# Norm of the last FFN on VectorE: two whole-unit operations with two tensor operands in place of four with pointer scalars, and a new order of VectorE's turn

## The chip, the cores and the metric

One Trainium2 chip, 8 cores, one program on all of them with different data. The metric is the device time of the slowest core in microseconds, as the median of several executions. The cores exchange nothing: four pairs of cores share four videos of eight frames, and the two of a pair take half of the frames each.

## The reference, cut to what matters

The input is 32 frames of 56 x 56 positions with 96 channels. Two layers follow each other; each has a convolution part and a feed-forward part (FFN), both with a residual. The change touches the last part only:

```python
# layer 1, second half: t is the frames as tokens of 96 channels
t = t + _L1_ffn_ref(_ln_t(t), L1_ffn_W1, L1_ffn_b1, L1_ffn_W2, L1_ffn_b2)

def _ln_t(v, eps=1e-5):
    m = jnp.mean(v, axis=-1, keepdims=True)
    s = jnp.var(v, axis=-1, keepdims=True)
    return (v - m) / jnp.sqrt(s + eps)

def _L1_ffn_ref(x, W1, b1, W2, b2):      # q_mul rounds to fp8 (e5m2), q_acc to fp16
    def _qlinear(x, W, b):
        y = q_acc(jnp.einsum('bsk,nk->bsn', q_mul(x), q_mul(W)))
        return q_acc(y + q_mul(b))
    h = jax.nn.relu(_qlinear(x, W1, b1))  # 96 -> 384
    return _qlinear(h, W2, b2)            # 384 -> 96
```

## The kernel before

A core keeps its whole half video in SBUF, in `spat`: 112 positions (two rows of the image) on the partitions, and for each of 28 row pairs 4 frames of 96 channels. The work goes in stages: A (first norm and projections), B (depthwise convolutions of the first layer as banded matmuls), C together with the first FFN, G (convolution of the second layer), and last the second FFN (l = 1). A stage begins when the one before it has ended.

**The last FFN** goes over 29 units (`UNITS`): 27 units of 4 frames and two of 2 frames. A unit takes these steps, each with its engine:

- `bn_f` (VectorE, L297): two bn_stats instructions over 2 frames each, into `stats`.
- `sd_f` (ScalarE, L306) and `rstd_f` (VectorE, L311): standard deviation and its reciprocal, in `st_rstd`.
- `norm_f` (VectorE, L1142): (x - mean) * rstd, rounded to fp8, into `f_x8`; one tensor_scalar for each frame, with the mean and rstd as pointer scalars (one number for each partition).
- `tr_f` (TensorE, L671) and `xT_f` (ScalarE, L890): transposed, into `f_xT`.
- `hid` (TensorE, L679) and `h16` (ScalarE, L898): the hidden layer, rounded to fp16.
- `relu` (VectorE, L1124): bias and ReLU, three tensor_scalar of 128x448 fp16.
- `h8`: rounded to fp8; on ScalarE (L906) for even units, on VectorE (L1133) for odd ones.
- `y` (TensorE, L688), `y16` (ScalarE, L912), `yb` (VectorE, L1148: the bias, a tensor_tensor with both inputs in SBUF).
- `res` (GpSimd, L1301): the residual, a tensor_tensor of 112x384 with both inputs in SBUF. It starts when `yb` of its unit has ended, and is GpSimd's only work in this stage. SyncE then stores the unit.

Each engine has its own list of turns: in turn k it does each step for the unit that is written beside it, and semaphores tie the engines together. VectorE's turn in the last FFN is

```python
            def turn(k, c):
                f = layer(1, c)
                f(rstd_f, k + 3)
                f(relu, k - 3)
                c(norm_f, k + 2)
                f(yb, k - 6)
                f(bn_f, k + 5)
                f(h8, k - 3)
            turns(UNITS, 5, 6, turn)
```

so k runs from -5 to 34; `norm_f` stands in turns -2 to 26, `yb` in turns 6 to 34, and `h8` (units 1, 3, ... 27) in turns 4, 6, ... 30. In the first FFN the norm is done by GpSimd, with two whole-unit operations (`norm_centre` L315, `norm_scale` L319) and a buffer `f_xn` of four units between them; in the last FFN `f_xn` isn't used before the change.

Of the kernel before, what the change touches and what calls it, by code (L numbers as in the profile page):

```python
# [18 lines left out]
ALU = mybir.AluOpType  # L19
# [7 lines left out]
C = 96  # L27
# [38 lines left out]
DEPTH = 4  # L66


def metaformer(nc, x, strips, frame_taps, weights, ffn_weights_in, constants, out):
# [5 lines left out]
    def place(name, shape, dt):  # L75
        size = {F32: 4, F16: 2, FP8: 1}[dt]
        for d in shape[1:]:
            size *= d
        t = nc.alloc_sbuf_tensor_at(name, shape, dt, offset=cursor[0])
        cursor[0] += size + (-size) % 32  # L80
        return t
# [26 lines left out]
    st_rstd = place("st_rstd", [POS, 2 + DEPTH, T], F32)  # L108
# [53 lines left out]
    f_xn = place("f_xn", [POS, DEPTH, OWN, C], F32)  # L162
    f_x8 = place("f_x8", [POS, DEPTH, X8_COLS], FP8)
# [18 lines left out]
    with ExitStack() as ctx:  # L182
# [40 lines left out]
        nF = [Norm("f0", 2, DEPTH), Norm("f1", 2, DEPTH)]  # L223
# [76 lines left out]
        moment = lambda i, m, count: stats[:, i, 0:count // 2, :].rearrange("p i (g m) -> p (i g) m", m=3)[:, :, m]  # L300
        wide = lambda a, count: a.unsqueeze(2).to_broadcast([POS, count, C])
# [19 lines left out]
        x8_cols = lambda u: f_x8[:, u, 0:OWN * C].rearrange("p (t c) -> p t c", t=OWN)  # L321
# [5 lines left out]
        frames = lambda n: OWN if n < R - 1 else OWN // 2  # L327
        slabs_of = lambda n: slice(OWN * row_of(n) + OWN // 2 * (n - row_of(n)), OWN * row_of(n) + OWN // 2 * (n - row_of(n)) + frames(n))
        x_unit = lambda n: spat[:, slabs_of(n), 0:C]
# [16 lines left out]
        def turns(count, lead, tail, turn):  # L346

            for k in range(-lead, count + tail):
                turn(k, lambda op, n, *h: op(n, *h) if 0 <= n < count else None)
# [5 lines left out]
        def layer(l, step):  # L355

            return lambda op, n, *h: step(lambda *a: op(l, *a), n, *h)
# [609 lines left out]
        def _(dve):  # L967
# [45 lines left out]
            def turn(k, a):  # L1013
                a(rstd_a, k + 2)
                if k == -2:
                    centre_weights()
                a(s_out, k - 1)
                a(bn_a, k + 3)
                a(t_out, k - 1, 0)
                a(t_out, k - 1, 1)  # L1020
                if k == 10:
                    ffn_biases()
            turns(R, 2, 1, turn)
            after_A(dve)
            dve.wait_ge(s_tmix_in, 16 * T)
# [61 lines left out]
            def turn(k, b):  # L1087
# [8 lines left out]
                b(out_t, k - 2)  # L1096
                b(out_s, k)
            turns(PAIRS, 3, 2, turn)
            mean_rows()
            after_B(dve)  # L1100
# [31 lines left out]
                        dve.wait_ge(sF[l].y_mm, n - 1)  # L1132
                    nc.vector.tensor_copy(h8_slot(n), h16_slot(l, n), saturate=False).then_inc(sF[l].h8[n % 2], 1)  # L1133

            def norm_f(n):

                i = nF[1].slot + n % DEPTH
                dve.wait_ge(nF[1].rstd, n + 1)
                if n - DEPTH + 1 > 0:
                    dve.wait_ge(sF[1].tr, n - DEPTH + 1)  # L1140
                for j in range(frames(n)):
                    op = nc.vector.tensor_scalar(f_x8[:, n % DEPTH, C * j:C * j + C], x_unit(n)[:, j, :], moment(i, 1, frames(n))[:, j:j + 1], st_rstd[:, i, j:j + 1],  # L1142
                                                 ALU.subtract, ALU.mult, saturate=False)
                op.then_inc(nF[1].normed, 1)

            def yb(l, n):
                dve.wait_ge(sF[l].y16, n + 1)
# [19 lines left out]
            def turn(k, u):  # L1167
# [9 lines left out]
                f(bn_f, k - 1)  # L1177
                c(q_mod, k)
            turns(UNITS, 0, 9, turn)
            after_C(dve)  # L1180

# [21 lines left out]
            def turn(k, c):  # L1203
                f = layer(1, c)
                f(rstd_f, k + 3)
                f(relu, k - 3)
                c(norm_f, k + 2)
                f(yb, k - 6)
                f(bn_f, k + 5)
                f(h8, k - 3)  # L1210
            turns(UNITS, 5, 6, turn)

        @block.gpsimd
# [196 lines left out]
```

## Time and profile before

| what | value |
|---|---|
| median of 3 runs | 644.85 us (644.45 to 645.11) |
| the profiled execution's own time | 643.42 us |
| its span on the slowest core (core 1) | 641.5 us (the cores: 637.5 to 641.5) |
| mean granted TensorE clock of core 1 | 0.922 |
| busy over the span: PE, PEld, VectorE (DVE), ScalarE (ACT), GpSimd (POOL) | 584.0, 501.1, 539.9, 455.4, 335.5 us |
| share of the chain that ended last: DVE f_x L1142 | 4% |

The span is the time from a core's first to its last instruction in one profiled execution. The busy times are sums over stages with different limits, so they don't say which engine bounds the last FFN; the rows of that stage do. The last bn_stats-to-store part of the program begins at about 542 us of the span, when stage G has ended.

### The profile page before, as it was taken

What the parts mean: (1) busy time and instruction counts of PE and PEld (TensorE: products, weight loads), DVE (VectorE), ACT (ScalarE), POOL (GpSimd) and SP (SyncE); (2) the same over time, 40 slices, a digit from 0 to 9 for tenths busy, and PEclk for the clock granted to TensorE, in tenths of its full rate; (3) what the DMA queues carried; (4) which work ended last, traced back from release to release, by engine and by line L of the source; (5) the groups of instructions that cost most, each with busy time, mean ns of one, the idle gap of its engine ahead of it and who ended that gap; (6) DMA issues with size and microseconds to landing.
All of it is one profiled execution on the core that took longest, in us unless ns stands there. A gap on an engine that the chain in (4) does not pass through costs nothing. (4 is left out here: it accounts for less than half of the span.)

```text
span 641.5 us, 14941 instructions; the slowest of 8 cores (637.5 to 641.5 us)
## 1 busy us (share of the span) xinstructions
PE 584.0 (91%) x5048; PEld 501.1 (78%) x5048; DVE 539.9 (84%) x1435; ACT 455.4 (71%) x906; POOL 335.5 (52%) x411
## 2 busy tenths in 40 slices
PE   5999999999999999999999999999879996777775
PEld 4888888898888888888878878778669995344453
DVE  4767776469999999999978999999965667999997
ACT  3666566688888888888638888878842322798896
POOL 5333334145565555555524788788874763032235
PEclk9999999999999999999999999999959998576555
DMA  8655637337756466544028422222006992012223
GB/s 221 179 155 168 187 99 202 120 90 183 182 161 161 128 161 160 130 128 122 2 65 225 120 71 72 70 69 73 20 1 172 259 234 59 2 45 55 55 55 98
DMA packets 37065, 76.32 MB, mean 119 GB/s; under 512 B 16474, under 2 KB 25114, under 8 KB 36798
## 3 DMA queue, kind: packets, MB, share of 16 engines
q1 hardware_dynamic: 36990, 75.36, 43.9%
q8 instruction: 42, 0.69, 0.5%
q14 instruction: 33, 0.27, 0.2%
HBM read 65.71 MB, written 15.23 MB: 126 GB/s over the span
## 5 line engine op out<-in xcount | busy, mean ns | idle before, releaser
L1301 POOL TENSOR_TENSOR spat<-spat,f_y 112x384 f32<-112x384 f32 (+1 forms) x58 | 59.8, 1032 | 91.7 <-DVE f_y L1148 91.7
L1245 POOL TENSOR_TENSOR p1t<-g1t,tgate 64x392 f32<-64x392 f32 x48 | 48.6, 1013 | 78.4 <-DVE acct L1073 72.6
L688 PEld LDWEIGHTS ps<-w2q,f_h 128*128 128x128 fp8e5 x672 | 43.1, 116 | 51.1 <-issue 32.1
L319 POOL TENSOR_TENSOR a_x<-a_x,st_rstd 112x768 f32<-112x768 f32 x28 | 41.1, 1469 | 64.6 <-DVE st_rstd L311 64.5
L688 PE MATMUL ps<-w2q,f_h 128*128 128x96 fp8e5 x672 | 50.1, 240 | 22.0 <-ACT f_y L912 18.9
L306 ACT ACTIVATE st_rstd<-stats,cols 112x4 f32<-112x4 f32 (+2 forms) x115 | 34.5, 300 | 43.1 <-DVE stats L297 42.6
L614 PE MATMUL ps<-g1s,b_w 112*112 112x108 f32 (+1 forms) x576 | 64.4, 261 | 0.3 <-DVE spat L1062 0.3
L614 PEld LDWEIGHTS ps<-g1s,b_w 112*112 112x112 f32 x576 | 63.6, 178 | 0.6 <-issue 0.6
L898 ACT ACTIVATE f_h<-ps 128x1344 f16<-128x1344 f32 (+1 forms) x49 | 60.9, 1243 | 0.1
L679 PE MATMUL ps<-f_xT,w1q 96*128 96x448 fp8e5 (+1 forms) x174 | 55.1, 438 | 4.2 <-ACT f_h L898 2.0
L614 PE MATMUL ps<-g_x,g_w 112*112 112x108 f32 (+1 forms) x576 | 57.7, 262 | 0.2
L1124 DVE TENSOR_SCALAR f_h<-f_h,b1q 128x448 f16<-128x448 f16 (+1 forms) x147 | 57.4, 443 | 0.5 <-ACT f_h L898 0.4
L614 PEld LDWEIGHTS ps<-g_x,g_w 112*112 112x112 f32 x576 | 57.1, 178 | 0.8 <-issue 0.8
L560 PEld LDWEIGHTS ps<-w_all,a_xB 97*128 97x128 f32 x392 | 48.1, 192 | 11.3 <-issue 11.3
L297 DVE BATCH_NORM_STATS2 stats<-spat 112x6 f32<-112x192 f32 x168 | 51.6, 347 | 2.9 <-POOL spat L1301 2.7
L1079 DVE TENSOR_TENSOR second<-acct,ps 64x196 f32<-64x196 f32 x96 | 49.5, 516 | 0.7
L1255 POOL TENSOR_TENSOR p2t<-g2t,tgate 64x392 f32<-64x392 f32 x48 | 48.6, 1013 | 0.0
L950 ACT ACTIVATE ps<-ps,cols,gate_in 112x448 f32<-112x448 f32 x24 | 16.7, 697 | 44.7 <-PE ps L614 44.7
L560 PE MATMUL ps<-w_all,a_xB 97*128 97x99 f32 x392 | 47.6, 273 | 0.0
L1031 DVE TENSOR_TENSOR b_wt<-tmix,consts 128x512 f32<-128x512 f32 x48 | 33.6, 702 | 14.8 <-PE ps L606 14.7
L831 ACT ACTIVATE b_tx<-second 128x392 f32<-128x392 f32 x48 | 44.5, 926 | 0.0
L997 DVE COPY second<-ps 128x396 f32<-128x396 f32 (+1 forms) x56 | 29.1, 520 | 16.7 <-PE ps L560 13.8
(123 smaller groups left out, 1636.5 us busy)
## 6 DMA issues: line engine op xcount, KB each, us to landing
b_w<-strip_copies SPq DMA_DIRECT2D x24, 593.2 KB, 6.1
g_w<-strip_copies SPq DMA_DIRECT2D x24, 593.2 KB, 6.8
b_w<-strip_copies SPq DMA_DIRECT2D x24, 397.2 KB, 6.2
a_x<-in_x SPq DMA_DIRECT2D x28, 336.0 KB, 3.6
q_scratch<-a_q SPq DMA_DIRECT2D x28, 168.0 KB, 2.8
c_q<-q_scratch SPq DMA_DIRECT2D x28, 168.0 KB, 2.3
c_x<-in_x SPq DMA_DIRECT2D x28, 168.0 KB, 2.3
y<-spat SPq DMA_DIRECT2D x27, 168.0 KB, 2.8
```

What stands on the lines that cost most here:

```text
L297: op = nc.vector.bn_stats(stats[:, s.slot + n % s.depth, i, :], src[:, 2 * i:2 * i + 2, :].rearrange("p t c -> p c t"))
L560: mm = nc.tensor.matmul(ps[:, A_T[h], CG * (b - lo):CG * (b - lo) + CG], a_xB[:, n % 2, TP * b:TP * b + TP], wft[:, :], start=True, stop=True)
L614: mm = nc.tensor.matmul(o[:, lo:hi], w[:, POS * (1 - off):POS * (2 - off)], rhs[:, lo + off * OWN:hi + off * OWN], start=(i == 0), stop=(i ...
L679: mm = nc.tensor.matmul(ps[:, f_bank(l, n) + m, 0:POS * frames(n)], w1q[l][:, 128 * m:128 * m + 128], f_xT[:, n % DEPTH, 0:POS * frames(n) ...
L688: mm = nc.tensor.matmul(ps[:, F_Y, C * j:C * j + C], f_h8[:, n % 2, HALF * m + POS * j:HALF * m + POS * j + 128], w2q[l][:, m, :], start=( ...
L831: nc.scalar.activation(b_tx[:, p % 2], t_block_cols(p, TP), ACT.Copy).then_inc(b_tx_in, 1)
L898: nc.scalar.activation(h16_slot(l, n), ps[:, f_bank(l, n):f_bank(l, n) + HB, 0:POS * frames(n)], ACT.Copy).then_inc(sF[l].h16, 1)
L1079: op = nc.vector.tensor_tensor(temp[0:OWNP, :, 2 * p + g], acct[0:OWNP, p % 2, g], ps[OWNP * g:OWNP * g + OWNP, B_TM[p % 3], 0:NT], ALU.add)
L1124: op = nc.vector.tensor_scalar(h16_slot(l, n)[:, m, :], h16_slot(l, n)[:, m, :], b1q[l][:, m:m + 1], 0.0, ALU.add, ALU.max)
L1245: nc.gpsimd.tensor_tensor(p1t[0:OWNP, p % 2], g1t[0:OWNP, p % 2], both(tgate[0:OWNP, 0]), ALU.mult).then_inc(b_p1t, 1)
L1255: nc.gpsimd.tensor_tensor(p2t[0:OWNP, p % 2], g2t[0:OWNP, p % 2], both(tgate[0:OWNP, 1]), ALU.mult).then_inc(b_p2t, 1)
L1301: nc.gpsimd.tensor_tensor(x_unit(n), x_unit(n), f_y[:, n % DEPTH, 0:frames(n)], ALU.add).then_inc(sF[l].out, 1)
```

## The change

`norm_f` becomes two steps. `norm_f_centre` subtracts the mean from a whole unit (up to 112x384, fp32) into `f_xn`; its second operand is a view of `stats` in which each frame's mean is repeated 96 times. `norm_f_scale` multiplies `f_xn` by rstd, repeated in the same way, and writes fp8 into `f_x8`. Each is one tensor_tensor. Centring is done for unit k + 3 and scaling for unit k + 2, so that a unit's two steps lie a turn apart. In the turn `h8` moves up to stand right behind `relu`, then come `yb`, the scaling, the centring, and `bn_f` last.

```diff
-            def norm_f(n):
+            def norm_f_centre(n):
 
                 i = nF[1].slot + n % DEPTH
+                dve.wait_ge(nF[1].stats, n + 1)
+                if n - DEPTH + 1 > 0:
+                    dve.wait_ge(nF[1].normed, n - DEPTH + 1)
+                nc.vector.tensor_tensor(f_xn[:, n % DEPTH, 0:frames(n)], x_unit(n), wide(moment(i, 1, frames(n)), frames(n)), ALU.subtract).then_inc(nF[1].centred, 1)
+
+            def norm_f_scale(n):
+
+                i = nF[1].slot + n % DEPTH
+                dve.wait_ge(nF[1].centred, n + 1)
                 dve.wait_ge(nF[1].rstd, n + 1)
                 if n - DEPTH + 1 > 0:
                     dve.wait_ge(sF[1].tr, n - DEPTH + 1)
-                for j in range(frames(n)):
-                    op = nc.vector.tensor_scalar(f_x8[:, n % DEPTH, C * j:C * j + C], x_unit(n)[:, j, :], moment(i, 1, frames(n))[:, j:j + 1], st_rstd[:, i, j:j + 1],
-                                                 ALU.subtract, ALU.mult, saturate=False)
-                op.then_inc(nF[1].normed, 1)
+                nc.vector.tensor_tensor(x8_cols(n % DEPTH)[:, 0:frames(n)], f_xn[:, n % DEPTH, 0:frames(n)], wide(st_rstd[:, i, 0:frames(n)], frames(n)), ALU.mult,
+                                        saturate=False).then_inc(nF[1].normed, 1)
...
                 f(rstd_f, k + 3)
                 f(relu, k - 3)
-                c(norm_f, k + 2)
+                f(h8, k - 3)
                 f(yb, k - 6)
+                c(norm_f_scale, k + 2)
+                c(norm_f_centre, k + 3)
                 f(bn_f, k + 5)
-                f(h8, k - 3)
```

VectorE, a turn with `h8` in the middle of the last FFN, before (f_x_97 is `f_x8`, f_h_99 and f_h_100 are `f_h16` and `f_h8`; behind "waits" stand the semaphores):

```order
L311 RECIPROCAL st_rstd<-st_rstd 112x4 [waits f1_sd]
L1124 TENSOR_SCALAR f_h_99<-f_h_99,b1q_63 128x448 [waits f1_hidden_fp16]
L1124 TENSOR_SCALAR f_h_99<-f_h_99,b1q_63 128x448 x2
L1142 TENSOR_SCALAR f_x_97<-spat,stats,st_rstd 112x96 [waits f1_transposed,f1_rstd]
L1142 TENSOR_SCALAR f_x_97<-spat,stats,st_rstd 112x96 x3
L1148 TENSOR_TENSOR f_y<-f_y,b2q_65 112x384 [waits f1_y_fp16]
L297 BN_STATS stats<-spat 112x6 [waits f1_normed]
L1133 CAST f_h_100<-f_h_99 128x1344 [waits f1_y_mm,f1_relu]
```

The same turn now (lines from L1141 on are those of the changed file: L1141 is the centring, L1150 the scaling, L1155 `yb`):

```order
L311 RECIPROCAL st_rstd<-st_rstd 112x4 [waits f1_sd]
L1124 TENSOR_SCALAR f_h_99<-f_h_99,b1q_63 128x448 [waits f1_hidden_fp16]
L1124 TENSOR_SCALAR f_h_99<-f_h_99,b1q_63 128x448 x2
L1133 CAST f_h_100<-f_h_99 128x1344 [waits f1_y_mm,f1_relu]
L1155 TENSOR_TENSOR f_y<-f_y,b2q_65 112x384 [waits f1_y_fp16]
L1150 TENSOR_TENSOR f_x_97<-f_xn,st_rstd 112x384 [waits f1_transposed,f1_rstd,f1_centred]
L1141 TENSOR_TENSOR f_xn<-spat,stats 112x384 [waits f1_normed,f1_stats]
L297 BN_STATS stats<-spat 112x6 [waits f1_normed]
```

Behind `yb`, whose end releases GpSimd's `res`, bn_stats came first and now the scaling and the centring do. `h8` waits for `f1_relu`, which the instruction right ahead of it now raises.

VectorE, turns 25 to 27 before, where the last norms lie:

```order
L1124 TENSOR_SCALAR f_h_99<-f_h_99,b1q_63 128x448 x3
L1142 TENSOR_SCALAR f_x_97<-spat,stats,st_rstd 112x96 x2
L1148 TENSOR_TENSOR f_y<-f_y,b2q_65 112x384
L1124 TENSOR_SCALAR f_h_third<-f_h_third,b1q_63 128x448 x3
L1142 TENSOR_SCALAR f_x_97<-spat,stats,st_rstd 112x96 x2
L1148 TENSOR_TENSOR f_y<-f_y,b2q_65 112x384
L1133 CAST f_h_100<-f_h_third 128x1344
L1124 TENSOR_SCALAR f_h_99<-f_h_99,b1q_63 128x448 x3
```

The same turns now:

```order
L1124 TENSOR_SCALAR f_h_99<-f_h_99,b1q_63 128x448 x3
L1155 TENSOR_TENSOR f_y<-f_y,b2q_65 112x384
L1150 TENSOR_TENSOR f_x_97<-f_xn,st_rstd 112x192
L1141 TENSOR_TENSOR f_xn<-spat,stats 112x192
L1124 TENSOR_SCALAR f_h_third<-f_h_third,b1q_63 128x448 x3
L1133 CAST f_h_100<-f_h_third 128x1344
L1155 TENSOR_TENSOR f_y<-f_y,b2q_65 112x384
L1150 TENSOR_TENSOR f_x_97<-f_xn,st_rstd 112x192
L1124 TENSOR_SCALAR f_h_99<-f_h_99,b1q_63 128x448 x3
```

The last centring is in turn 25 and the last scaling in turn 26; from turn 27 on `relu` follows `yb` directly, as before. No other engine's list changes.

## Rows read from the trace of the kernel before

**Rows 1.** The head of the page: span and instructions.
```profile
span 641.5 us, 14941 instructions; the slowest of 8 cores (637.5 to 641.5 us)
```

**Rows 2.** Busy time by stretch, core 1: the middle of the last FFN.
```profile
core 1: us, PE busy (x) PEld busy (x) DVE busy (x) ACT busy (x) POOL busy (x), PEclk, DMA share, GB/s
563.20:615.30 52.10, 37.80 (x307) 23.09 (x305) 52.10 (x186) 46.61 (x74) 14.99 (x17) 0.63 0.22 54
```

**Rows 3.** Timeline of VectorE, two turns: start, duration (us), engine, line, operation.
```profile
582.10 1.22 DVE L1133 CAST f_h<-f_h 128x1344 fp8e5<-128x1344 f16 x1
583.24 0.16 DVE L311 RECIPROCAL st_rstd<-st_rstd 112x4 f32<-112x4 f32 x1
583.33 0.79 DVE L1124 TENSOR_SCALAR f_h<-f_h,b1q 128x448 f16<-128x448 f16 x3
584.04 1.04 DVE L1142 TENSOR_SCALAR f_x<-spat,stats,st_rstd 112x96 fp8e5<-112x96 f32 x4
585.00 0.35 DVE L1148 TENSOR_TENSOR f_y<-f_y,b2q 112x384 f16<-112x384 f16 x1
585.26 0.61 DVE L297 BATCH_NORM_STATS2 stats<-spat 112x6 f32<-112x192 f32 x2
585.80 0.15 DVE L311 RECIPROCAL st_rstd<-st_rstd 112x4 f32<-112x4 f32 x1
585.88 1.05 DVE L1124 TENSOR_SCALAR f_h_third<-f_h_third,b1q 128x448 f16<-128x448 f16 x3
...
588.61 1.23 DVE L1133 CAST f_h<-f_h_third 128x1344 fp8e5<-128x1344 f16 x1
```

**Rows 4.** Timeline of GpSimd in those two turns.
```profile
585.42 0.88 POOL L1301 TENSOR_TENSOR spat<-spat,f_y 112x384 f32<-112x384 f32 x1 [2.82 <-DVE f_y L1148]
```

**Rows 5.** Timeline of VectorE and GpSimd, turns 24 and 25.
```profile
620.30 0.35 DVE L1148 TENSOR_TENSOR f_y<-f_y,b2q 112x384 f16<-112x384 f16 x1
620.57 0.85 DVE L1133 CAST f_h<-f_h 128x1344 fp8e5<-128x1344 f16 x1
621.41 1.38 DVE L1124 TENSOR_SCALAR f_h<-f_h,b1q 128x448 f16<-128x448 f16 x3
...
620.73 1.44 POOL L1301 TENSOR_TENSOR spat<-spat,f_y 112x384 f32<-112x384 f32 x1 [1.93 <-DVE f_y L1148]
```

**Rows 6.** Timeline of VectorE: `relu` of turn 7.
```profile
563.21 1.38 DVE L1124 TENSOR_SCALAR f_h<-f_h,b1q 128x448 f16<-128x448 f16 x3
```

**Rows 7.** Timeline of VectorE and GpSimd, turn 26.
```profile
623.45 0.82 DVE L1124 TENSOR_SCALAR f_h_third<-f_h_third,b1q 128x448 f16<-128x448 f16 x3
624.19 1.13 DVE L1142 TENSOR_SCALAR f_x<-spat,stats,st_rstd 112x96 fp8e5<-112x96 f32 x2
...
623.61 1.40 POOL L1301 TENSOR_TENSOR spat<-spat,f_y 112x384 f32<-112x384 f32 x1 [1.45 <-DVE f_y L1148]
```

**Rows 8.** By line: engine, operation, count, duration in ns (min/median/max), first and last start.
```profile
L1073 DVE TENSOR_TENSOR acct<-p1t,p2t x48: 547/552/1285, 137.7 to 322.8; 64x392 f32<-64x392 f32 x48
L1165 DVE TENSOR_TENSOR spat<-ps,c_x x28: 532/559/560, 330.6 to 459.8; 112x384 f32<-112x384 f32 x28
L340 DVE TENSOR_TENSOR g_x<-second,d_mr x3: 928/942/945, 479.7 to 481.4; 112x448 f32<-112x448 f32 x3
```

**Rows 9.** Timeline of VectorE, first FFN: bn_stats right behind its input's writer.
```profile
330.55 0.56 DVE L1165 TENSOR_TENSOR spat<-ps,c_x 112x384 f32<-112x384 f32 x1 [1.12 <-PE ps L730]
331.15 0.62 DVE L297 BATCH_NORM_STATS2 stats<-spat 112x6 f32<-112x192 f32 x2
```

**Rows 10.** Timeline, stage B: tensor_tensor pairs of VectorE, with and without GpSimd.
```profile
204.87 0.69 DVE L1031 TENSOR_TENSOR b_wt<-tmix,consts 128x512 f32<-128x512 f32 x1 [0.22 <-PE ps L606]
205.48 0.51 DVE L1052 TENSOR_TENSOR p1s<-g1s,sgate 112x224 f32<-112x224 f32 x1
...
205.24 0.50 POOL L334 TENSOR_TENSOR b_w<-b_w,consts 112x80 f32<-112x80 f32 x1 [0.66 <-DMA b_w<-strip_copies]
...
269.42 0.38 DVE L1052 TENSOR_TENSOR p1s<-g1s,sgate 112x224 f32<-112x224 f32 x1
```

**Rows 11.** Timeline, first FFN: `h8` of VectorE behind `yb`, and GpSimd.
```profile
435.68 0.85 DVE L1133 CAST f_h<-f_h 128x1344 fp8e5<-128x1344 f16 x1
...
435.52 1.70 POOL L319 TENSOR_TENSOR second<-spat,st_rstd 112x384 f32<-112x384 f32 x1 [0.42 <-PE ps L706]
```

## The prediction

> **What bounds the kernel now.** I read the page's head first: a span of 641.5 us [rows 1]. The profiled execution took 643.42 us, 1.43 us less than the median of 644.85, so I work out a difference against 643.42 and add it to the median. A measurement of this kernel can tell a change from none from about 0.2% on, 1.3 us.
>
> Then the busy times of the last FFN's middle [rows 2]: of 52.10 us VectorE is busy 52.10, ScalarE 46.61, TensorE 37.80, at a granted clock of 0.63, between its two levels of 1.2 and 2.4 GHz. Here VectorE bounds, and what it gains or loses is time until another engine takes over.
>
> Last the timelines [rows 3, 4], for a turn's pieces from start to next start. Two turns, from one `h8` to the next, take 588.61 - 582.10 = 6.51 us, 3.26 each. Pieces: reciprocal 0.09, `relu` 0.71 (583.33 to 584.04), norm 0.96 (584.04 to 585.00), `yb` 0.27, bn_stats 0.53. Three instructions of the same kind take more at other places: `relu` from 585.88 takes 1.05, not 0.79, and `h8` takes 1.22, where it takes 0.85 in [rows 5]. GpSimd's `res` explains it [rows 4]: it runs from 585.42 to 586.30, and the stretched instruction ends its wait when `res` ends. So VectorE and GpSimd exclude each other for some instructions: `relu`, `h8`, the norm [rows 7], and a tensor_tensor with two inputs in SBUF [rows 10]. bn_stats runs on beside GpSimd: it takes 0.61 for two with `res` beside it [rows 3], and 0.62 with GpSimd idle [rows 9].
>
> **The change part by part.**
>
> *The norm's own price.* Out: four tensor_scalar at 0.24 from start to start, 0.96 a turn [rows 3]. In: two fp32 tensor_tensor of 384 elements. None of that shape with two SBUF inputs is in the trace; the nearest is one of 392 elements at 0.552, and one of 384 with PSUM at 0.559 [rows 8]. I take 0.55. An instruction starts about 0.08 before the end of the one ahead (620.57 against 620.65 in [rows 5]), so two cost 2 x 0.47 = 0.94: 0.02 less a turn, 29 turns, **-0.6 us**. The dear end is the one strided tensor_tensor, 0.942 for 448 elements [rows 8], or 0.80 for 384; were the centring priced so, 0.25 more a turn, +7.3 us in all. I don't take it, since that one gathers single channels from far apart and the centring reads whole frames.
>
> By the Trainium skill (VectorE: DVE Perf Modes, "The TRN2 errata — SBUF-src ops pay a fixed extra latency per instruction") an instruction costs 58 cycles and its elements, which a one-source operation gets through two at a time and a fp32 tensor_tensor one at a time: an estimate of 4 x 0.11 = 0.44 us before and 2 x 0.46 = 0.92 now, +0.48 a turn or +13.9 us instead of my -0.6. The 0.24 us steps of the norm [rows 3] don't agree with its first half, so the rows decide.
>
> *`h8` right behind `relu`.* It now waits for a semaphore that the instruction just ahead raises. Such a pair is the bn_stats that waits for L1165 [rows 9]: it starts at 331.15, 0.04 behind the writer's end (331.11), not 0.08 ahead of it: 0.12 lost. Twelve turns (4, 6, ... 26): **+1.4 us**. Bounds: nothing, and twice as much.
>
> *The collisions that go.* From `relu` of turn 7 at 563.21 [rows 6] to that of turn 26 at 623.45 [rows 7] pass 60.24 us in 19 turns. Without collisions they would take 19 x (0.09 + 0.71 + 0.96 + 0.27) = 38.6, bn_stats 15 x 0.53 + 2 x 0.27 = 8.5 and nine `h8` at 0.77 = 6.9: 54.0. So 6.2 us are VectorE's wait for `res`, 0.33 a turn. In turn 26 the norm waits too: 1.13 for two that take 0.24 + 0.32 = 0.56 at the pace of [rows 3]. In the new order `res` falls on the norm's pieces and is over before `relu` and `h8`: **-6.8 us**.
>
> *The collision that comes.* `yb` ends, and `res` starts 0.08 later. The next instruction has by then started; with `h8` as the next, `res` starts 0.16 behind it [rows 5], waits until it ends (621.42) and ends 0.74 after that (622.16). Now the scaling is the next: `res` waits for its end, 0.55 after its start. Who goes first then, `res` or the centring, which starts 0.08 before that end? In [rows 5] and [rows 7] `relu` and the norm start 0.01 and 0.08 before the end of the instruction ahead, find `res` waiting, and lose to it: 1.38 and 1.13 us. In [rows 10] the pair is of the new kind, two tensor_tensor with a semaphore between: GpSimd's L334 came at 205.24, waited for the end of L1031 (205.56), and the next tensor_tensor stretched from 0.38 to 0.51, ending 0.25 behind GpSimd. So I take it that `res` goes first and the centring waits for all of it. In times from the scaling's start: `res` ends at 0.55 + 0.74 = 1.29; the centring 0.55 - 0.13 = 0.42 later (its duration less what [rows 10] show: 0.38 against 0.25), at 1.71, where it would end at 0.47 + 0.55 = 1.02. That is 0.69 a turn. Turns with both `yb` and a centring are 6 to 25: 20 x 0.69 = **+13.8 us**. Bounds: 0 (the centring goes first) and 0.91 (`res` ahead of the scaling; below).
>
> *At no cost.* bn_stats comes some 2 us later in the turn than the norm did, but its reader on ScalarE has over a turn, and longer turns give it more; if that cover went, ScalarE's `sd_f` would be late first. SyncE, TensorE, ScalarE and GpSimd keep their lists; `res` is some 0.4 us later, and the stores behind it wait for nothing else. At the end `relu` of turn 27 follows `yb` closely, as before, and waits as before.
>
> **Sum**: -0.6 + 1.4 - 6.8 + 13.8 = +7.8 us: 651.2 against this execution, **652.6 us** against the median. A turn takes 3.6 us in place of 3.2, so ScalarE and TensorE, slack at 3.2, stay hidden.
>
> **The rivals.**
>
> *The centring keeps its place ahead of `res`* (faster). For it: three `relu` follow each other and hold GpSimd off until the last has ended; and in [rows 11] GpSimd came during `yb`, 0.16 before `h8` started, yet waited for all of `h8` (1.70 us). Then `res` runs beside bn_stats and ends with the reciprocal: the term of 13.8 is nought, the sum -6.0. Turns would be (54.0 + 1.1 - 0.4) / 19 = 2.88 us, below ScalarE's 46.61 / 16 = 2.91, so ScalarE stops the gain at 19 x (3.17 - 2.91) = 4.9: 640 us. Against it: the pairs of [rows 5, 7, 10], each with a semaphore between. It decides if fewer than about half of the 20 centrings wait. The Trainium skill (SBUF — State Buffer, "SBUF: two separate sides") says that whoever starts first gets the shared ports for the whole instruction, which would rule this rival out; [rows 11] show that it isn't always so.
>
> *The centring waits only in some turns*, as those with `h8` and those without have different timing: half of 13.8, sum +0.9, 645.7 us.
>
> *Dearer still*: `res` gets in ahead of the scaling too, which then waits 0.91 (`res` would end 1.31 after `yb`'s start, the scaling at 1.73 where it ends at 0.82): 20 x 0.22 = 4.4 more, 657.0 us. Against it: every `h8` that follows `yb` has won that race. Or the strided price for the centring: 660 us.
>
> *The change doesn't do what it says*: excluded, as the lists show the new instructions in the new order.
>
> **How the numbers follow.** The forecast has 0.68 (its own range 650 to 656, for the bounds of the `h8` term and a tensor_tensor between 0.54 and 0.60), the faster rival 0.15, the mixed one 0.07, the dearer ones 0.10. The mixed case's lower half counts as no change or faster. Slower: 0.68 + 0.10 and a little of the mixed case, 0.79; within 0.2%: 0.04; faster: 0.17. The range from 645.0 to 659.0 leaves out the faster rival and the far end of the dear ones, 0.20 together.
>
> **What would show it.** In the changed profile: the scaling at 0.55 us, the centring near 1.2 us in turns 6 to 25 and 0.55 in turns -3 to 5; `res` at about 1.28 us, not 0.88 (0.40 of wait for the scaling); `relu` at 0.79 for three in every turn to 26 and `h8` at 0.85; `h8` starting 0.04 behind `relu`'s end; two turns 7.3 us long. It is wrong if the centring takes 0.55 beside a `res` of 1.7 us (the faster rival), if the scaling is the long one (the dearer), or if ScalarE is busy throughout.

## The result and the profile after

The changed kernel takes 648.39 us (median of 20 executions), the one before, run beside it, 645.58 (20). The ratio is **1.0045, 95% interval 1.0025 to 1.0064**: slower by 2.9 us, with an interval of 1.6 to 4.1. The forecast was +7.8. Executions that fell in the chip's slower state are left out of every ratio.

The page after is that of core 6, whose extra length lies ahead of the last FFN; I read core 1 again, as before. The head of the page, then two rows of the view of all cores:

```profile
span 648.7 us, 14916 instructions; the slowest of 8 cores (640.9 to 648.7 us)
```
```profile
core 1: 643.8 us, clock 0.913
core 6: 648.7 us, clock 0.917
```

Single executions differ by more than the effect, so the last FFN is measured by itself: from the end of the last tensor_tensor of stage G on VectorE (542.35 us in core 1 before, 541.19 after) to the end of SyncE's last store instruction (L431). This length is 97.5 us before (median of eight cores; 97.1 to 97.8) and **99.8 us after** (99.6 to 100.5): +2.3 us. All lengths of "the FFN" below are meant so. To the end of the last `res` it is 96.9 us before and 99.2 after, +2.3 as well.

The timeline of VectorE, two turns of core 1, start and duration in us; it answers to [rows 3]:

```profile
585.36 0.84 DVE L1124 TENSOR_SCALAR f_h_third<-f_h_third,b1q 128x448 f16<-128x448 f16 x3
586.23 0.86 DVE L1133 CAST f_h<-f_h_third 128x1344 fp8e5<-128x1344 f16 x1
587.01 0.35 DVE L1155 TENSOR_TENSOR f_y<-f_y,b2q 112x384 f16<-112x384 f16 x1
587.27 0.55 DVE L1150 TENSOR_TENSOR f_x<-f_xn,st_rstd 112x384 fp8e5<-112x384 f32 x1
587.74 1.24 DVE L1141 TENSOR_TENSOR f_xn<-spat,stats 112x384 f32<-112x384 f32 x1
588.91 0.61 DVE L297 BATCH_NORM_STATS2 stats<-spat 112x6 f32<-112x192 f32 x2
589.44 0.15 DVE L311 RECIPROCAL st_rstd<-st_rstd 112x4 f32<-112x4 f32 x1
589.51 0.79 DVE L1124 TENSOR_SCALAR f_h<-f_h,b1q 128x448 f16<-128x448 f16 x3
590.23 0.35 DVE L1155 TENSOR_TENSOR f_y<-f_y,b2q 112x384 f16<-112x384 f16 x1
590.50 0.55 DVE L1150 TENSOR_TENSOR f_x<-f_xn,st_rstd 112x384 fp8e5<-112x384 f32 x1
590.96 0.55 DVE L1141 TENSOR_TENSOR f_xn<-spat,stats 112x384 f32<-112x384 f32 x1
591.43 0.61 DVE L297 BATCH_NORM_STATS2 stats<-spat 112x6 f32<-112x192 f32 x2
```

GpSimd in the same turns, `res` (L1309 now); it answers to [rows 4]:

```profile
587.44 1.13 POOL L1309 TENSOR_TENSOR spat<-spat,f_y 112x384 f32<-112x384 f32 x1 [1.86 <-DVE f_y L1155]
590.65 1.60 POOL L1309 TENSOR_TENSOR spat<-spat,f_y 112x384 f32<-112x384 f32 x1 [2.08 <-DVE f_y L1155]
```

`relu` and `h8` are as short as forecast in turns 7 to 26 (0.79 to 0.85 and 0.86, against up to 1.38 and 1.22 before), but for `relu` of turn 24, which takes 1.02. The centring shows two outcomes. In the turn with `h8` it takes 1.24, 0.69 more than alone, and `res` 1.13: `res` got in when the scaling ended at 587.82, and the centring ends at 588.98. In the turn without `h8` it takes 0.55, and `res` waited for it too: 1.60. Core 1 has nine turns of the first kind, all with `h8`, the last of them with a centring of 192 elements at 1.04, and the seven other cores have the same nine: 72 waits in 160 turns. They are the even turns 8 to 24. Turn 6 has `h8` too, but there `res` starts 0.51 us behind the scaling and not 0.16, and the centring keeps its place.

The timeline of VectorE around turn 26, where the rest went. The bracket is idle time and what ended it, here ScalarE's `h16`:

```profile
623.20 0.35 DVE L1141 TENSOR_TENSOR f_xn<-spat,stats 112x192 f32<-112x192 f32 x1
624.31 0.83 DVE L1124 TENSOR_SCALAR f_h_third<-f_h_third,b1q 128x448 f16<-128x448 f16 x3 [0.76 <-ACT f_h_third L898]
...
627.50 0.83 DVE L1124 TENSOR_SCALAR f_h<-f_h,b1q 128x448 f16<-128x448 f16 x3 [0.93 <-ACT f_h L898]
...
629.31 0.88 DVE L1124 TENSOR_SCALAR f_h<-f_h,b1q 128x448 f16<-128x448 f16 x3 [0.71 <-ACT f_h L898]
```

From this turn on VectorE stands idle ahead of `relu`: 3.5 us a core (median of eight cores), against 1.3 before, where turn 26 had no gap [rows 7]. `relu` of turn 26 starts at 83.1 us of the FFN, not 81.1, and 0.76 of these 2.0 are the gap ahead of it. Behind it the idle time costs little: from the start of this `relu` to the end of the FFN are 16.7 us, against 16.4 before.

### The profile page after: what moved, and what is told of

It reads as the page before. It is cut to its first block, busy times and chain, and to the rows that moved or that the text cites. A ratio compares the mean times of both kernels' runs of the same rounds, so it can differ in the third digit from the quotient of the medians.

```text
span 648.7 us, 14916 instructions; the slowest of 8 cores (640.9 to 648.7 us)
## 1 busy us (share of the span) xinstructions
PE 589.1 (91%) x5048; PEld 503.6 (78%) x5048; DVE 539.7 (83%) x1381; ACT 454.9 (70%) x906; POOL 338.7 (52%) x411
## 4 chain that ended last, share of the span: by engine, by line
PE 61%; DVE 20%; issue 8%; ACT 7%; DMA 1%; POOL 1%; SPq 0%; DVEq 0%; POOLq 0%; ACTq 0%
PE ps L614 14%; PE ps L560 7%; PE ps L606 5%; DVE f_h L1124 4%; DVE stats L297 4%; PE ps L597 4%; PE ps L551 3%; ACT b_tx L831 3%; PE ps L542 3%; PE ps L535 3%; PE ps L584 3%; PE ps L634 3%; PE ps L598 3%; PE ps L730 2%; PE ps L512 2%
## 5 line engine op out<-in xcount | busy, mean ns | idle before, releaser
L1309 POOL TENSOR_TENSOR spat<-spat,f_y 112x384 f32<-112x384 f32 (+1 forms) x58 | 65.5, 1131 | 91.5 <-DVE f_y L1155 91.5
L614 PE MATMUL ps<-g_x,g_w 112*112 112x108 f32 (+1 forms) x576 | 59.6, 263 | 1.8 <-issue 0.8
L679 PE MATMUL ps<-f_xT,w1q 96*128 96x448 fp8e5 (+1 forms) x174 | 56.6, 447 | 3.7 <-ACT f_xT L890 1.7
L1124 DVE TENSOR_SCALAR f_h<-f_h,b1q 128x448 f16<-128x448 f16 (+1 forms) x147 | 55.8, 432 | 2.2 <-ACT f_h L898 2.0
L950 ACT ACTIVATE ps<-ps,cols,gate_in 112x448 f32<-112x448 f32 x24 | 16.7, 697 | 47.8 <-PE ps L614 47.8
L997 DVE COPY second<-ps 128x396 f32<-128x396 f32 (+1 forms) x56 | 29.0, 520 | 16.4 <-PE ps L560 13.7
```

What stands on the lines that cost most here:

```text
L614: mm = nc.tensor.matmul(o[:, lo:hi], w[:, POS * (1 - off):POS * (2 - off)], rhs[:, lo + off * OWN:hi + off * OWN], start=(i == 0), stop=(i ...
L679: mm = nc.tensor.matmul(ps[:, f_bank(l, n) + m, 0:POS * frames(n)], w1q[l][:, 128 * m:128 * m + 128], f_xT[:, n % DEPTH, 0:POS * frames(n) ...
L1124: op = nc.vector.tensor_scalar(h16_slot(l, n)[:, m, :], h16_slot(l, n)[:, m, :], b1q[l][:, m:m + 1], 0.0, ALU.add, ALU.max)
L1309: nc.gpsimd.tensor_tensor(x_unit(n), x_unit(n), f_y[:, n % DEPTH, 0:frames(n)], ALU.add).then_inc(sF[l].out, 1)
```

## The experiments

Each kernel's turn is given by its diff. The table has the FFN of all (median of the eight cores of the profiled execution, and their range), the time of two turns (mean over turns 9 to 23), the centrings (in e8 the scalings) that `res` made wait, of 160 on eight cores, and the ratio to the kernel before, run beside it. The FFN is the sharper measure, though each comes from one execution. e7 and e8 have two executions each, and their ratios say little.

| kernel | FFN, us | two turns, us | waits of 160 | ratio |
|---|---|---|---|---|
| before | 97.5 (97.1 to 97.8) | 6.42 | - | 1 |
| changed | 99.8 (99.6 to 100.5) | 6.65 | 72 | 1.0045 [1.0025, 1.0064] |
| e1, order alone | 104.1 (103.5 to 104.5) | 7.09 | - | 1.0085 [1.0055, 1.0115] |
| e2, two operations alone | 97.0 (96.6 to 97.2) | 6.38 | - | 1.0008 [0.9982, 1.0033] |
| e3, `h8` a turn later | 95.8 (94.5 to 96.2) | 6.27 | 45 | 0.9996 [0.9963, 1.0030] |
| e4, bn_stats behind `yb` | 99.8 (99.5 to 100.3) | 6.72 | 16 | 1.0036 [1.0006, 1.0067] |
| e5, old norm, `relu` and bn_stats behind `yb` | 91.7 (91.5 to 91.8) | 5.87 | - | 0.9915 [0.9860, 0.9970] |
| e6, as e5 with two operations | 92.9 (92.9 to 93.2) | 6.04 | - | 0.9944 [0.9884, 1.0003] |
| e7, reciprocal ahead of `yb` | 102.0 (101.3 to 102.8) | 6.88 | 93 | 1.0127 [1.0031, 1.0223] |
| e8, as e3, centring first | 95.6 (92.6 to 98.3) | 6.33 | 41 | 0.9970 [0.9896, 1.0044] |
| e9, bn_stats a unit earlier | 99.4 (98.5 to 100.3) | 6.65 | 76 | 1.0001 [0.9963, 1.0039] |
| e10, centring ahead of `relu` | 94.7 (94.4 to 95.2) | 6.16 | - | 0.9965 [0.9929, 1.0002] |

### e1: the new order with the old norm

```diff
-                c(norm_f, k + 2)
+                f(h8, k - 3)
                 f(yb, k - 6)
+                c(norm_f, k + 2)
                 f(bn_f, k + 5)
-                f(h8, k - 3)
```

> The new order with the old norm of four tensor_scalar (relu, h8, yb, norm, bn_stats). Theory (a semaphore hands the ports to GpSimd): the first tensor_scalar starts before res asks and has no semaphore behind it, so the four stay together as three relu do, res (GpSimd's residual addition) ends 0.74 us behind the fourth, and relu of the next turn waits about 0.2 us: no 1.2 us operation; two turns take about 2 x 2.54 + 0.77 + 0.15 (h8 behind relu) + 2 x 0.2 = 6.4 us and the last FFN (97.5 us before, 99.9 with the change) about 97 to 98. Rival (GpSimd gets in at any boundary, without semaphore too): one tensor_scalar of the four takes about 1 us in some turns and two turns take up to 7.4 us, the FFN 100 or more.

The FFN is 104.1 us, 6.6 above the kernel before. The timeline of VectorE and GpSimd of e1:

```profile
586.31 0.35 DVE L1148 TENSOR_TENSOR f_y<-f_y,b2q 112x384 f16<-112x384 f16 x1
586.58 1.60 DVE L1142 TENSOR_SCALAR f_x<-spat,stats,st_rstd 112x96 fp8e5<-112x96 f32 x4
...
586.74 0.90 POOL L1301 TENSOR_TENSOR spat<-spat,f_y 112x384 f32<-112x384 f32 x1 [2.21 <-DVE f_y L1148]
```

Four tensor_scalar that take 1.04 alone [rows 3] take 1.60, and `res` is 0.90 long: it gets in after the first of the four, and the second waits. It does so in every turn from 7 to 26, on all cores, though no semaphore stands between these two. So a pair can be lost without a semaphore, and the semaphores in the pairs of [rows 5, 7, 10] were no ground for letting `res` win. The rival was right, with an FFN of over 100. The new order's cost comes with either form of the norm, and the old form pays more of it.

### e2: the two operations in the old order

```diff
                 f(relu, k - 3)
-                f(h8, k - 3)
-                f(yb, k - 6)
                 c(norm_f_scale, k + 2)
                 c(norm_f_centre, k + 3)
+                f(yb, k - 6)
                 f(bn_f, k + 5)
+                f(h8, k - 3)
```

> The two tensor_tensor in the old order (relu, scaling, centring, yb, bn_stats, h8). Theory (the operations cost the same as the four, and what the change costs is order and collisions): scaling and centring take 0.55 each everywhere, relu and h8 are stretched as before the change (1.05 and 1.22 us), two turns take 6.5 us, and the kernel is within 0.2% of before: FFN 97 to 98 us, with 0.4 us more at its head, as a centring now comes ahead of each bn_stats. Rival (the tensor_tensor themselves cost): FFN 99.5 us or more though the order is the old one.

97.0 us, 0.5 below the kernel before. The timeline of VectorE of e2:

```profile
582.54 0.55 DVE L1150 TENSOR_TENSOR f_x<-f_xn,st_rstd 112x384 fp8e5<-112x384 f32 x1
583.01 0.55 DVE L1141 TENSOR_TENSOR f_xn<-spat,stats 112x384 f32<-112x384 f32 x1
```

Scaling and centring take 0.55 each and start 0.47 apart. The 0.5 is made up of three parts: the first `relu` starts 0.4 later, as a centring now comes ahead of each bn_stats; from there to `relu` of turn 26 are 0.65 less, close to the 0.6 forecast for the norm's own price; and the end is 0.2 shorter. The whole time shows no difference (1.0008). `h8` takes 1.22 as before. So all that the change costs, but for the 0.4 at the head, is in the order.

### e3: `h8` taken out of the turn's pair

```diff
                 f(rstd_f, k + 3)
+                f(h8, k - 4)
                 f(relu, k - 3)
-                f(h8, k - 3)
```

> The change, but with h8 of a unit at the head of the next turn, ahead of relu (reciprocal, h8, relu, yb, scaling, centring, bn_stats), so that yb always follows relu and h8 needs no fresh semaphore. In the changed kernel the centring waits for res in the turns where h8 stands ahead of yb (1.24 us) and not in the others (0.55). Theory A (what runs ahead of yb decides the race): the centring takes 0.55 in all turns, res 1.60, two turns take 2 x 2.53 + 0.77 = 5.83 us, and the last FFN is 92 to 94 us, 4 us below before, where ScalarE (2.91 us a turn) becomes the bound. Theory B (the race is decided by the length of the turn or by chance of phase): some centrings still wait, each 0.69 us, up to 7.2 us a pair, FFN up to 101.

95.8 us, as in theory B: forty-five centrings wait, 115 keep their place, and here every `yb` comes behind a `relu`. All 45 lie in even turns, though `h8` now stands in the odd ones. The timeline of VectorE and GpSimd shows both outcomes:

```profile
582.52 0.55 DVE L1150 TENSOR_TENSOR f_x<-f_xn,st_rstd 112x384 fp8e5<-112x384 f32 x1
582.99 1.24 DVE L1141 TENSOR_TENSOR f_xn<-spat,stats 112x384 f32<-112x384 f32 x1
...
586.51 0.55 DVE L1150 TENSOR_TENSOR f_x<-f_xn,st_rstd 112x384 fp8e5<-112x384 f32 x1
586.98 0.55 DVE L1141 TENSOR_TENSOR f_xn<-spat,stats 112x384 f32<-112x384 f32 x1
...
582.68 1.13 POOL L1309 TENSOR_TENSOR spat<-spat,f_y 112x384 f32<-112x384 f32 x1 [0.97 <-DVE f_y L1155]
...
586.66 1.60 POOL L1309 TENSOR_TENSOR spat<-spat,f_y 112x384 f32<-112x384 f32 x1 [2.85 <-DVE f_y L1155]
```

The sum from the changed kernel fits: 27 fewer waits on eight cores are 27 x 0.69 / 8 = 2.3 us, the pair of `relu` and `h8` with its semaphore gives back 1.9 (below), and 99.8 - 4.2 = 95.6 against 95.8 measured.

### e4: bn_stats right behind `yb`

```diff
                 f(yb, k - 6)
+                f(bn_f, k + 5)
                 c(norm_f_scale, k + 2)
                 c(norm_f_centre, k + 3)
-                f(bn_f, k + 5)
```

> The change with bn_stats moved right behind yb (relu, h8, yb, bn_stats, scaling, centring), so that res runs beside bn_stats and the scaling, not the centring, meets its end. Theory: the scaling is stretched from 0.55 to about 0.95 in all turns, the centring 0.55, two turns take 6.0 + 2 x 0.4 = 6.8 us (6.69 with the change), but bn_stats ends 1 to 1.6 us earlier in the turn, so ScalarE is less late at the end and the last 18 us shrink by about 1 us: FFN 99 to 100.5. Rival (bn_stats' place has no effect at the end): FFN 101 or more, its excess spread over all turns.

99.8 us, as the theory had it. The timeline of VectorE and GpSimd of e4:

```profile
586.18 0.92 DVE L1150 TENSOR_TENSOR f_x<-f_xn,st_rstd 112x384 fp8e5<-112x384 f32 x1
...
585.81 0.88 POOL L1309 TENSOR_TENSOR spat<-spat,f_y 112x384 f32<-112x384 f32 x1 [2.03 <-DVE f_y L1155]
```

`res` starts during bn_stats, runs at once, and the scaling waits 0.38 in each of the turns 7 to 21; in turns 22 and 23, which have one bn_stats instruction and not two, it waits 0.64, and in turns 6 and 24 the centring waits (the 16 of the table). VectorE's idle time ahead of `relu` at the end is 0.5 us, not 3.5, and the first `relu` starts at 9.8 us of the FFN, not 10.3: both hang on where bn_stats stands. But from `relu` of turn 26 to the end are 16.6 us here too: `relu` of turns 27 and 28 waits for `res` (1.44 and 1.45 in core 1) where it came late before. What is gained at the head and ahead of turn 26 is paid for by the 0.38 of each turn.

### e5 and e6: `relu` and bn_stats behind `yb`

The order of e5, with the old norm, and of e6, with the two operations in its place:

```diff
+                f(yb, k - 6)
+                f(relu, k - 3)
+                f(bn_f, k + 5)
                 f(rstd_f, k + 3)
-                f(relu, k - 3)
                 c(norm_f, k + 2)
-                f(yb, k - 6)
-                f(bn_f, k + 5)
                 f(h8, k - 3)
```

> The old norm (four tensor_scalar) in a third order: yb, relu, bn_stats, reciprocal, norm, h8. Theory (three relu that follow yb keep GpSimd out until the third ends, as in turn 26 before the change, and bn_stats needs no shared port): res asks during the first relu, waits for the third (about 1.4 us long), runs beside bn_stats and the reciprocal, and only the first norm operation meets its end, with 0.05 to 0.15 us of wait a turn in place of 0.33. Two turns take about 6.1 us, the last FFN 93.5 to 95 us (97.5 before), the kernel 0.4 to 0.6% below before. Rival (which operation wins at a boundary is chance, whatever it is): some relu of 0.9 us appear in the middle of the FFN, two turns take 6.5 us or more, FFN 97 or more.

> The same third order with scaling and centring in place of the four: yb, relu, bn_stats, reciprocal, scaling, centring, h8. Theory (the two operations cost 0.02 to 0.03 us a turn less than the four, and nothing else when res is elsewhere): 0.3 to 0.7 us below the kernel with the old norm in this order, as in the old order (97.0 against 97.5), the scaling stretched by 0.05 to 0.15 us, the centring 0.55 throughout: FFN 93 to 94.5. Rival (two inputs in SBUF wait longer for res): the scaling at 0.8 us or more, FFN 96 or more.

**e5 beats both kernels**: 91.7 us, 5.8 below the kernel before, and 0.9915 [0.9860, 0.9970] of its whole time. The timeline of VectorE, then GpSimd, of e5:

```profile
580.58 0.35 DVE L1148 TENSOR_TENSOR f_y<-f_y,b2q 112x384 f16<-112x384 f16 x1
580.85 0.83 DVE L1124 TENSOR_SCALAR f_h<-f_h,b1q 128x448 f16<-128x448 f16 x3
581.58 0.62 DVE L297 BATCH_NORM_STATS2 stats<-spat 112x6 f32<-112x192 f32 x2
582.12 0.16 DVE L311 RECIPROCAL st_rstd<-st_rstd 112x4 f32<-112x4 f32 x1
582.19 1.02 DVE L1142 TENSOR_SCALAR f_x<-spat,stats,st_rstd 112x96 fp8e5<-112x96 f32 x4
...
585.68 0.85 DVE L1133 CAST f_h<-f_h_third 128x1344 fp8e5<-128x1344 f16 x1
...
581.01 1.40 POOL L1301 TENSOR_TENSOR spat<-spat,f_y 112x384 f32<-112x384 f32 x1 [1.92 <-DVE f_y L1148]
```

`res` waits for the third `relu`, whose end is 581.68, and then needs 0.73, which bn_stats and the reciprocal cover but for the last 0.2. In turns 7 to 21 nothing on VectorE is stretched; from turn 22 on, where bn_stats is short or missing, the norm is (1.26, 1.26 and 1.53 us in turns 22 to 24), and at the end `relu` of turns 28 to 31. Two turns take 5.87 us against 6.42: most of the 0.33 a turn that the forecast had for the collisions is what this order wins. I had expected 93.5 to 95 us, with 0.05 to 0.15 a turn lost at the norm, and there is none.

e6 is the slower of the two, 92.9, where two operations were expected to be the faster. Its timeline of VectorE shows the reason:

```profile
580.61 0.62 DVE L1150 TENSOR_TENSOR f_x<-f_xn,st_rstd 112x384 fp8e5<-112x384 f32 x1
```

In turns 7 to 21 the scaling meets the end of `res` and takes 0.62, not 0.55; next starts are 0.55 apart, not 0.47. That is 0.08 a turn, or 0.16 in two of the 0.17 by which two turns are longer (6.04 and 5.87). With hardly a collision left to avoid, the two operations bring nothing.

### e7 and e8: what decides the race

e7 puts the reciprocal between `h8` and `yb`; e8 is e3 with the centring ahead of the scaling.

```diff
-                f(rstd_f, k + 3)
                 f(relu, k - 3)
                 f(h8, k - 3)
+                f(rstd_f, k + 3)
                 f(yb, k - 6)
```

> The change with the reciprocal moved between h8 (or relu) and yb, so that yb follows the same small operation in every turn. In the changed kernel the centring waited for res in all 72 turns in which h8 stood ahead of yb and in none of the 80 others. Theory A (the operation right ahead of yb decides): all turns alike, either all centrings 0.55 us (two turns about 6.0 us, FFN about 95 to 96) or all 1.24 (two turns about 7.4, FFN about 104). Theory B (a matter of a few ns that differs from turn to turn): a mix, FFN between.

```diff
                 f(yb, k - 6)
-                c(norm_f_scale, k + 2)
                 c(norm_f_centre, k + 3)
+                c(norm_f_scale, k + 2)
```

> h8 at the head of the next turn as in the run in which 45 of 160 centrings waited, with centring ahead of scaling. Theory A (the race depends on operands or output type): the second operation, now the scaling to fp8, waits in all turns or in none: FFN about 94.5 or 101. Theory B (chance of a few ns at the boundary of two tensor_tensor of 0.55 us): again a part of the turns, some 20 to 40%: FFN 95 to 97.

The timeline of VectorE of e7, in a turn without `h8`, and then of e8:

```profile
598.83 0.16 DVE L311 RECIPROCAL st_rstd<-st_rstd 112x4 f32<-112x4 f32 x1
598.92 0.32 DVE L1155 TENSOR_TENSOR f_y<-f_y,b2q 112x384 f16<-112x384 f16 x1
...
599.63 1.23 DVE L1141 TENSOR_TENSOR f_xn<-spat,stats 112x384 f32<-112x384 f32 x1
```
```profile
580.59 1.24 DVE L1150 TENSOR_TENSOR f_x<-f_xn,st_rstd 112x384 fp8e5<-112x384 f32 x1
```

In e7 the instruction ahead of `yb` is the same in all turns, and still 93 centrings wait and 67 don't. In e8 the second of the pair is the scaling, and 41 scalings wait. So neither the instruction ahead of `yb` nor which of the two operations stands second decides. Nor does when `res` starts, by e3: it comes 0.151 to 0.161 us behind the scaling's start where the centring keeps its place, and 0.151 to 0.158 where it waits.

The FFN follows the count of waits: e7 has 21 more than the changed kernel, 1.8 us of its 2.2. It does so within one execution too: in e8 the core with one wait has an FFN of 92.6 us, the core with nine 98.3.

The waits aren't spread evenly. Of the 327 in the changed kernel, e3, e7, e8 and e9 (below), 302 lie in the even turns 8 to 24 (of 360 there) and 25 in odd ones (of 400). That holds in e3 and e8, where `h8` stands in the odd turns, as it does where it stands in the even ones.

### e9: bn_stats a unit earlier

```diff
-                f(bn_f, k + 5)
-            turns(UNITS, 5, 6, turn)
+                f(bn_f, k + 6)
+            turns(UNITS, 6, 6, turn)
```

> The changed kernel with one thing altered: in each turn bn_stats is done for unit k + 6, not k + 5, at the same place at the turn's end. Its duration and everything it collides with stay; only its reader on ScalarE, the standard deviation, gets its input a whole turn sooner. Theory 1 (bn_stats at the turn's end starts ScalarE's turn late, so that the fp16 hidden layer comes late): VectorE's idle time ahead of relu, 3.7 us in the changed kernel from turn 26 on, falls below 1 us, the last FFN goes from 99.8 to between 96.9 and 99.0 us, and the centring still waits in about 9 turns a core. Theory 2 (ScalarE has simply too much to do there, and the late statistics only take time that it would wait anyway): the idle time stays at 3 to 4 us and the FFN at 99.5 to 100.3.

The idle time ahead of `relu` from turn 26 on falls from 3.5 to 0.5 us, so bn_stats at the turn's end causes it. But the FFN only falls from 99.8 to 99.4, and the cores' ranges overlap: by that median the first theory has the cause and not the price. To the end of the last `res` the fall is clearer, from 99.2 (99.0 to 99.2) to 98.3 (97.9 to 98.6). And four of e9's cores have a tenth wait, in turn 7; the four with nine, as in the changed kernel, end their last `res` at 97.9 to 98.1, 1.1 to 1.3 below its 99.2. The timeline of VectorE of e9 says why it isn't the whole 3.0:

```profile
625.29 0.81 DVE L1124 TENSOR_SCALAR f_h_third<-f_h_third,b1q 128x448 f16<-128x448 f16 x3
626.13 1.42 DVE L1133 CAST f_h<-f_h_third 128x1344 fp8e5<-128x1344 f16 x1
...
628.01 1.45 DVE L1124 TENSOR_SCALAR f_h<-f_h,b1q 128x448 f16<-128x448 f16 x3
...
629.73 1.45 DVE L1124 TENSOR_SCALAR f_h<-f_h,b1q 128x448 f16<-128x448 f16 x3
```

`relu`, no longer late, comes while `res` runs and takes 1.45 where the changed kernel has 0.83 and 0.88 behind a gap. In the changed kernel waiting for ScalarE has there taken the place of waiting for GpSimd.

### e10: the centring away from `res`

```diff
                 f(rstd_f, k + 3)
+                c(norm_f_centre, k + 3)
                 f(relu, k - 3)
                 f(h8, k - 3)
                 f(yb, k - 6)
                 c(norm_f_scale, k + 2)
-                c(norm_f_centre, k + 3)
                 f(bn_f, k + 5)
```

> The changed kernel with the centring moved from behind the scaling to the place between the reciprocal and relu: reciprocal, centring (unit k + 3), relu, h8, yb, scaling, bn_stats. GpSimd's residual then waits for the scaling and runs beside bn_stats, and no instruction of VectorE stands where it could lose to it. Theory 1 (the waiting centring is what the new order costs, 9 turns a core at 0.69 us): the centring takes 0.55 us in all turns, the residual 1.1 to 1.2, and the last FFN goes from 99.8 to about 99.8 - 6.2 = 93.6 us (93.0 to 94.6; below 93 if the lateness of ScalarE shrinks too), 0.994 of the kernel before. Theory 2 (ScalarE bounds by then): the centring is free, but VectorE's idle time grows by as much and the FFN stays above 96 us. Theory 3 (the residual, once it waits, beats the reciprocal or the relu too): relu takes over 0.9 us in those turns, and the FFN stays near 99 us.

94.7 us, 5.1 below the changed kernel, just past the first theory's 93.0 to 94.6. The timeline of VectorE and GpSimd of e10:

```profile
589.16 0.55 DVE L1150 TENSOR_TENSOR f_x<-f_xn,st_rstd 112x384 fp8e5<-112x384 f32 x1
589.63 0.62 DVE L297 BATCH_NORM_STATS2 stats<-spat 112x6 f32<-112x192 f32 x2
590.17 0.16 DVE L311 RECIPROCAL st_rstd<-st_rstd 112x4 f32<-112x4 f32 x1
590.24 0.63 DVE L1141 TENSOR_TENSOR f_xn<-spat,stats 112x384 f32<-112x384 f32 x1
...
589.33 1.13 POOL L1309 TENSOR_TENSOR spat<-spat,f_y 112x384 f32<-112x384 f32 x1 [2.39 <-DVE f_y L1155]
```

`res` is 1.13 in turns 7 to 24 and ends here at 590.46, beside bn_stats, the reciprocal and the first 0.2 of the centring, which takes 0.63 in turns 8 to 22 (more in turns 23 to 25, where bn_stats is short or missing). Two turns lose 0.69 and gain 2 x 0.08: 0.53 of 6.69, over nine pairs 4.8 of the 5.1. So the waiting centring is shown as the largest cost of the new order, and its size by an edit of its own.

## Why the direction was right and the size wrong

The forecast was -0.6 + 1.4 - 6.8 + 13.8 = +7.8; the FFN is +2.3. The range, down to 645.0, held the measured 648.39 (its runs of the kernel before are 0.7 us above those that the forecast started from), but by its width: the forecast's own range of 650 to 656 didn't. That the direction was right is near to luck too: with the nine waits that came, its own terms would have made -0.6 + 1.4 - 6.8 + 6.2 = +0.2.

**The step that failed** is "I take it that `res` goes first and the centring waits for all of it", for all of "turns 6 to 25: 20 x 0.69 = +13.8 us". The wait, where it comes, is what was worked out: 1.24 - 0.55 = 0.69 us. It comes in nine turns, not twenty: 9 x 0.69 = 6.2, and two turns take 6.65 us, not 7.3. The semaphore between the pairs of [rows 5, 7, 10], by which I chose, doesn't decide: without one the norm's second tensor_scalar loses in turns 7 to 26 of e1, and with one 88 of 160 centrings keep their place. The rival with a mixed outcome had the mechanism, "those with `h8` and those without have different timing", at 0.07. For the changed kernel it describes what happened; as a rule it fell with e3, where the outcomes mix with no `h8` ahead of `yb`. The evidence for both ends stood in the rows, [rows 11] and [rows 5, 7, 10], and the sum took one of them for all turns.

By the Trainium skill (SBUF — State Buffer, "SBUF: two separate sides") whoever starts first gets the shared ports for its whole instruction. The waits agree: the centring never interrupts a `res`. But where it keeps its place, `res` has waited since 590.65, and the centring, which starts at 590.96, goes ahead of it; the order in which the two came doesn't say who is next.

**The other steps:**

- *The norm's own price*, -0.6: as forecast. Scaling and centring have 0.55 us each, 0.47 apart, and e2 measures -0.65 between `relu` of turn 3 and that of turn 26. By the Trainium skill (VectorE: DVE Perf Modes, "The TRN2 errata — SBUF-src ops pay a fixed extra latency per instruction") 0.92 for the two was estimated; the trace's 2 x 0.47 = 0.94 agrees. The estimate from the same section of the Trainium skill for the four tensor_scalar, 0.44, is less than half of the 0.96 of [rows 3].
- *`h8` behind `relu`*, +1.4: mis-sized. It starts 0.87 behind `relu`'s start (585.36 to 586.23), where 0.71 is the plain pace: 0.155 each by the unrounded times, 12 of them +1.9.
- *The collisions that go*, -6.8: nearly as forecast. Of the `relu` and `h8` of turns 7 to 26 only `relu` of turn 24 is stretched, by 0.2. At the end it isn't as forecast: `relu` of turn 27, of which the forecast says that it "waits as before" (1.45 us before), takes 0.83 behind a gap of 0.93, and the waits for `res` come back in turns 30 and 31 (1.28).
- *"At no cost"*: the step failed twice. The centring stands ahead of bn_stats in the first turns, and the fill of the pipeline is 0.4 us longer. In the changed kernel's first turns (timeline of VectorE) bn_stats for unit 2 starts 0.44 after the reciprocal's own slot, where it followed at once:

```profile
542.29 0.16 DVE L311 RECIPROCAL st_rstd<-st_rstd 112x4 f32<-112x4 f32 x1
542.37 0.53 DVE L1141 TENSOR_TENSOR f_xn<-spat,stats 112x384 f32<-112x384 f32 x1
542.81 0.61 DVE L297 BATCH_NORM_STATS2 stats<-spat 112x6 f32<-112x192 f32 x2
...
551.48 0.83 DVE L1124 TENSOR_SCALAR f_h<-f_h,b1q 128x448 f16<-128x448 f16 x3 [0.37 <-ACT f_h L898]
```

  And the cover of "over a turn" for bn_stats does run out. `sd_f` is late first, as the forecast named it (timeline of ScalarE of the changed kernel), and `h16` after it:

```profile
616.03 0.30 ACT L306 ACTIVATE st_rstd<-stats,cols 112x2 f32<-112x2 f32 x1 [0.76 <-DVE stats L297]
```

  That is the idle time of 3.5 us, of which e9 shows that more than half would be a wait for `res` otherwise.
- *`res` at about 1.28 us* was a slip of the forecast: 1.29 was counted from the scaling's start, and `res` starts 0.16 behind it. 1.29 - 0.16 = 1.13 is measured.

The account is then 0.4 (fill) - 0.6 + 1.9 - 6.8 + 6.2 = +1.1 of the +2.3. Of the other 1.2, 0.76 is the gap ahead of `relu` of turn 26, 0.18 the stretched `relu` of turn 24, and 0.31 lies behind the start of `relu` of turn 26, where idle time and waits for `res` replace each other: 1.25 together. In e9, whose turn 26 has no gap, the cores with nine waits take back about as much, 1.1 to 1.3; that doesn't show each part by itself.

**What stays open** is what decides between GpSimd, which is waiting, and VectorE's next instruction. It isn't the semaphore (e1), the instruction ahead of `yb` (e7), the kind of the second operation (e8) or the start of `res` (e3). In the changed kernel and in e9 the waits nearly all fall in turns with `h8`, 72 of 72 and 72 of 76, and in e7 all 72 such turns from 8 on wait. But what these turns share with those of e3 and e8 is that they are even: `res` and the scaling work on an even unit there, the centring and `relu` on an odd one, and ScalarE makes `h8` of every second unit. No run changes that pairing by itself, so which part of it counts isn't shown, nor why only some of the even turns wait in e3 and e8. That it hangs on a few nanoseconds between an end and a start is only a guess.

## What to carry to other kernels

Ask of each released GpSimd instruction which VectorE instructions stand behind its releaser, and put there the ones that it can't stretch: in e5 three `relu` that kept GpSimd out and then a bn_stats that runs beside it took away the waiting of turns 7 to 21, and moving three lines was worth more than the two-operation norm. Where two engines race for the same ports, price the outcome by turns that show it and count both outcomes; don't multiply one of them by all turns. Before "off the path" is written beside a moved instruction, follow its reader for a whole turn, and at the ends of the loop.

## What the runs showed of the hardware

- Three tensor_scalar of 448 fp16 elements (`relu`) hold GpSimd off until the last has ended: in e5 `res` starts at 581.01, takes 1.40, and ends 0.73 behind the third; it takes 1.40 to 1.41 in all turns from 7 to 26, on all cores. Four of 96 fp32 elements (the norm) don't: in e1 `res` is in after the first, 0.90 long.
- Two fp32 tensor_tensor of 384 elements, with a semaphore between, lose the ports in some turns and keep them in others: 45 waits of 160 in e3, 93 in e7, 41 in e8. In the five orders that have the pair behind `yb` at this place, 302 of 327 waits fall in even turns.
- A VectorE instruction that meets the last 0.2 us of a GpSimd one is stretched by 0.08 (scaling in e6, centring in e10). The norm of four in e5 isn't in turns 7 to 21: 1.02 against 1.04 [rows 3], though it too starts 0.2 before `res` ends.
